# Attention stage: maxima transposed between the last key and the last feature scores and placed by one transfer; log loads issued by SyncE; lift argument ahead of the last masking

## The edit

The two right-hand stair operands become one buffer of [P, HEADS, 2, P], whose row 0 takes the maxima of both sides by one transfer; `stair_prev_l` is turned so that its row 0 is the one of ones. SyncE issues the loads of the logs. TensorE transposes the maxima (and makes the products of the state) ahead of the last feature scores instead of behind them. ScalarE copies the maxima ahead of the last exponential, and makes `qf_high` behind it. VectorE makes the lift argument ahead of the last masking.

```diff
@@ -876,8 +876,8 @@
                 ident_strips = sb("ident_strips", [P, PER_G, STRIP], BF16, scope)
                 stair_own_l = sb("stair_own_l", [P, P], BF16, scope)
                 stair_prev_l = sb("stair_prev_l", [P, P], BF16, scope)
-                stair_own_r = sb("stair_own_r", [P, HEADS, P], BF16, scope)
-                stair_prev_r = sb("stair_prev_r", [P, HEADS, P], BF16, scope)
+
+                stair_r = sb("stair_r", [P, HEADS, 2, P], BF16, scope)
 
                 gmask = sb("gmask", [P, 2, P], BF16, scope)
 
@@ -961,7 +961,7 @@
                     def on_gpsimd(pool):
                         nc.gpsimd.memset(proj_bd[:, :, :], 0.0).then_inc(blank, 1)
                         zero = [(ident16, 0.0), (mask_q, 0.0), (triangles, 0.0), (ident_strips, 0.0), (stair_own_l, 1.0), (stair_prev_l, 1.0),
-                                (stair_own_r, 0.0), (stair_prev_r, 0.0), (gmask[:, 0, :], LOCAL_SHARE),
+                                (stair_r, 0.0), (gmask[:, 0, :], LOCAL_SHARE),
                                 (gmask[:, 1, :], 1.0), (low_rows, 1.0),
                                 ]
                         for buf, value in zero:
@@ -988,9 +988,9 @@
                             select(triangles[rows, 1, :], ALU.is_ge, MASKED, 0, [[-1, STRIP]], 1)
 
                         select(stair_own_l[:, :], ALU.is_ge, 0.0, 0, [[1, P]], -1)
-                        select(stair_prev_l[:, :], ALU.is_ge, 0.0, 0, [[-1, P]], 1)
-                        select(stair_own_r[:, :, :], ALU.not_equal, MASKED, -1, [[0, HEADS], [-1, P]], 1)
-                        select(stair_prev_r[:, :, :], ALU.not_equal, MASKED, 1, [[0, HEADS], [-1, P]], 1)
+                        select(stair_prev_l[:, :], ALU.is_ge, 0.0, P - 1, [[-1, P]], -1)
+                        select(stair_r[:, :, 0, :], ALU.not_equal, MASKED, -1, [[0, HEADS], [-1, P]], 1)
+                        select(stair_r[:, :, 1, :], ALU.not_equal, MASKED, -P, [[0, HEADS], [1, P]], 1)
 
 
                         select(gmask[:, 0, :], ALU.is_ge, 0.0, 0, [[1, P]], -1)
@@ -1482,10 +1482,22 @@
 
                             @block.sync
                             def _(sp):
+                                def load_logs(n):
+                                    if n > LAST:
+                                        return
+                                    wait(sp, kf32_ready, n)
+                                    sp.dma_start(log_blk[:, :, :],
+                                                  log_k[n:n + 1, :, :, :].rearrange("a p g q -> (a p) g q"))\
+                                        .then_inc(log_loaded, 16)
+
+                                for n in range(2):
+                                    load_logs(n)
                                 for n in range(NBLK):
                                     sp.wait_ge(max_rows_ready, n + 1)
-                                    sp.dma_start(stair_own_r[0:1, :, :], max_rows[:, :]).then_inc(max_placed, 16)
-                                    sp.dma_start(stair_prev_r[P - 1:P, :, :], max_rows[:, :]).then_inc(max_placed, 16)
+                                    sp.dma_start(stair_r[0:1, :, :, :], max_rows[:, :].unsqueeze(1).broadcast_to([HEADS, 2, P]))\
+                                        .then_inc(max_placed, 16)
+                                    load_logs(n + 2)
+                                sp.wait_ge(log_loaded, 16 * NBLK)
 
                             @block.tensor
                             def _(pe):
@@ -1669,7 +1681,7 @@
 
                                 def key_scores(n, g):
                                     if g == 0:
-                                        pe.wait_ge(max_placed, 32 * (n + 1))
+                                        pe.wait_ge(max_placed, 16 * (n + 1))
                                         pe.wait_ge(q_low_ready, n + 1)
                                         pe.wait_ge(kf_tok_ready, n + 1)
                                         wait(pe, f_ready, GROUPS * n)
@@ -1683,15 +1695,14 @@
                                         pe.wait_ge(p_ready, GROUPS * n + 3)
                                     dst = pairs[K_PAIR[g]]
                                     half, rows = divmod(g, 2)
-                                    stairs = ((stair_own_l, stair_own_r), (stair_prev_l, stair_prev_r))
+                                    stairs = (stair_own_l, stair_prev_l)
+                                    steps = stair_r[:, :, :, :].rearrange("p (g r) s q -> p g r s q", r=PER_G)
                                     last_side = sides(n)[-1]
                                     for bank in range(ROWS):
                                         for side in sides(n):
-                                            left, right = stairs[side]
-                                            steps = right[:, :, :].rearrange("p (g r) q -> p g r q", r=PER_G)
                                             nc.tensor.matmul(
                                                 dst[:, bank, :].rearrange("p (g s q) -> p g s q", s=2, q=P)[:, :, side, :],
-                                                left[:, :], steps[:, GS * half:GS * (half + 1), ROWS * rows + bank, :],
+                                                stairs[side][:, :], steps[:, GS * half:GS * (half + 1), ROWS * rows + bank, side, :],
                                                 start=(side == 0), stop=False)
                                     for side in sides(n):
                                         at = (n - side) % RING
@@ -1775,10 +1786,10 @@
                                         query_scores(s, 3)
                                     if before >= 0:
                                         key_scores(before, 3)
-                                        feature_scores(before, 3)
                                     if now:
                                         maxima_state(s)
                                     if before >= 0:
+                                        feature_scores(before, 3)
                                         weighted_probs(before, 1)
                                         weighted_features(before, 1)
                                 pe.wait_ge(p_ready, GROUPS * NBLK)
@@ -1795,14 +1806,6 @@
                                     wait(act, vq_product, n - 1)
                                     nc.scalar.activation(x_high[:, n % 2, :, :], xn_ch[:, :, n * P:(n + 1) * P], ACT.Copy)\
                                         .then_inc(x_high_ready, 1)
-
-                                def load_logs(n):
-                                    if n > LAST:
-                                        return
-                                    wait(act, kf32_ready, n)
-                                    act.dma_start(log_blk[:, :, :],
-                                                  log_k[n:n + 1, :, :, :].rearrange("a p g q -> (a p) g q"))\
-                                        .then_inc(log_loaded, 16)
 
                                 def key_exponentials(n):
                                     if n > LAST:
@@ -1857,6 +1860,8 @@
                                         .then_inc(qf32_ready, 1)
                                     wait(act, inc_product, added_until(n - 3))
                                     nc.scalar.activation(kf_tok[:, n % 3, :], dst[:, 1, :], ACT.Copy).then_inc(kf_tok_ready, 1)
+
+                                def high_features(n):
                                     act.wait_ge(qf32_ready, n + 1)
                                     wait(act, f_product, GROUPS * (n - 1))
                                     nc.scalar.activation(qf_high[:, n % 2, :, :], qf32[:, n % 2, :, :], ACT.Copy)\
@@ -1883,7 +1888,7 @@
 
                                 def place_maxima(n):
                                     act.wait_ge(max_turned, n + 1)
-                                    wait(act, max_placed, 32 * n)
+                                    wait(act, max_placed, 16 * n)
                                     nc.scalar.activation(max_rows[:, :], pairs[MAX_PAIR][:, 1, :].bitcast(BF16)[0:HEADS, 0:P],
                                                          ACT.Copy).then_inc(max_rows_ready, 1)
 
@@ -1901,11 +1906,9 @@
                                     nc.scalar.activation(sums[:, 1, :], ps_global[:, :], ACT.Copy).then_inc(global_kept, 1)
 
                                 high_x(0)
-                                load_logs(0)
                                 key_exponentials(0)
                                 high_key_features(0)
                                 high_x(1)
-                                load_logs(1)
                                 splits(0)
 
                                 for s in range(NBLK + 1):
@@ -1923,20 +1926,19 @@
                                     if now:
                                         splits(s + 1)
                                         turned_features(s)
+                                        place_maxima(s)
```

(7 more changed lines are left out.)

## What the kernel has to compute

```
q_prime, q_ls = features(q, proj)     # exp(log features - max) + 1e-4
k_prime, k_ls = features(k, proj)
kv = cumsum(k_prime[..., None] * v[..., None, :], axis=-3)
global_out = einsum('bhlm,bhlmd->bhld', q_prime, kv)
global_qk = (q_prime @ k_prime.T * SCALE + mask), negative entries set to 0
l_scores = q @ k.T * SCALE + mask     # mask: keep j <= i and j >= i - WINDOW
log_norm = logaddexp(logsumexp(l_scores),
                     log(q_prime . cumsum(k_prime) - sum(global_qk)) + q_ls + k_ls)
g_prime_scale = exp(q_ls + k_ls - log_norm)
out = (softmax(l_scores - log_norm) - global_qk * g_prime_scale) @ v
      + global_out * g_prime_scale
x = x + out @ out_w.T + out_b
```

## Baseline

| | before |
|---|---|
| median of 3 runs | 1278.48 us |
| lowest, highest | 1276.79, 1279.26 us |
| time of the profiled execution | 1281.49 us |
| its span | 1279.6 us |
| mean granted TensorE clock over the span | 0.939 |
| TensorE matmul busy | 1111.4 us (87%) |
| VectorE busy | 797.0 us (62%) |
| ScalarE busy | 709.5 us (55%) |
| GpSimd busy | 233.3 us (18%) |

### Profiler output for the unedited kernel

The page is one execution under the profiler, slowest core; times in us unless marked ns, Lnnn a source line. Parts: engine busy times, 40 slices in busy tenths (PEclk is TensorE's granted clock), DMA queues, the critical chain, the costliest instruction groups (busy, mean ns, idle before and its releaser), DMA issues. The chain is left out here.

```text
span 1279.6 us, 42798 instructions
## 1 busy us (share of the span) xinstructions
PE 1111.4 (87%) x18238; PEld 761.0 (59%) x18238; DVE 797.0 (62%) x1878; ACT 709.5 (55%) x1450; POOL 233.3 (18%) x278
## 2 busy tenths in 40 slices
PE   5999855895899999999999799999999998699984
PEld 3454423342577777777777577777777776445442
DVE  6386887463456666666666556656656664339586
ACT  4677865253444554554544544554554553577787
POOL 3100000002322322322322322322322320000000
PEclk9999887797789999999999889999999998799987
DMA  6000000143000000000000000000000000000011
GB/s 196 1 1 1 2 0 1 33 146 101 10 20 12 12 20 12 12 20 12 12 20 11 11 19 11 12 20 12 12 19 12 12 12 3 0 1 1 17 50 66
DMA packets 38458, 30.20 MB, mean 24 GB/s; under 512 B 8064, under 2 KB 34048, under 8 KB 38272
## 3 DMA queue, kind: packets, MB, share of 16 engines
q1 hardware_dynamic: 33664, 19.10, 5.0%
q10 hardware_dynamic: 4608, 8.39, 2.2%
HBM read 14.64 MB, written 12.58 MB: 21 GB/s over the span
## 5 line engine op out<-in xcount | busy, mean ns | idle before, releaser
L2026 DVE TENSOR_TENSOR feats<-pair,gmask 128x1024 f32<-128x1024 f32 x120 | 147.0, 1225 | 132.8 <-PE pair L1624 132.2
L1877 ACT ACTIVATE probs<-pair 128x1024 f32<-128x1024 f32 x120 | 122.3, 1019 | 68.1 <-PE pair L1702 68.1
L2006 DVE TENSOR_REDUCE neg_max<-pair 128x4 bf16<-128x640 f32 (+1 forms) x128 | 104.2, 814 | 78.7 <-PE pair L1576 71.9
L434 PE MATMUL ffn_ps<-ffn_act,packed 128*128 128x512 f32 x192 | 100.8, 650 | 0.0
L396 PE MATMUL ffn_ps<-xn_ch,packed 128*128 128x512 f32 x192 | 93.1, 608 | 0.0
L1624 PE MATMUL pair<-qf_high,kf_high 32*128 32x128 f16 x992 | 91.8, 218 | 0.7 <-ACT kf_tok L1859 0.7
L1624 PE MATMUL pair<-qf_high,kf_low 32*128 32x128 f16 x992 | 91.7, 217 | 0.0
L1624 PE MATMUL pair<-qf_low,kf_high 32*128 32x128 f16 x992 | 91.7, 217 | 0.0
L1845 ACT ACTIVATE q_tok<-q_tok 128x256 f32<-128x256 f32 x32 | 13.4, 418 | 138.1 <-DVE q_tok L1965 138.1
L1692 PE MATMUL pair<-stair_own_r,stair_own_l 128*128 128x256 bf16 x256 | 65.0, 284 | 27.7 <-ACT probs L1877 19.4
L1837 ACT ACTIVATE k_lowhigh<-k,low_rows 128x512 f16<-128x512 f32 x32 | 23.1, 722 | 96.5 <-DVE k L1951 96.5
(11 more groups left out here) (278 smaller groups left out, 3088.7 us busy)
## 6 DMA issues: line engine op xcount, KB each, us to landing
log_k<-logs_sb SPq DMA_DIRECT2D x8, 1024.0 KB, 5.4
log_blk<-log_k ACTq DMA_DIRECT2D x32, 256.0 KB, 2.7
x_tok<-L_attn_x_dram SPq DMA_DIRECT2D x8, 512.0 KB, 8.3
out_dram<-ffn_finals SPq DMA_DIRECT2D x8, 512.0 KB, 2.8
qkv_rows<-L_attn_Wqkv_w_dram SPq DMA_DIRECT2D x1, 768.0 KB, 4.9
packed<-ffn_packed_dram SPq DMA_DIRECT2D x1, 581.5 KB, 4.9
stair_own_r<-max_rows SPq DMA_DIRECT2D x32, 4.0 KB, 2.0
stair_prev_r<-max_rows SPq DMA_DIRECT2D x32, 4.0 KB, 2.0
```

Source lines behind the costliest of these rows:

```text
L434: nc.tensor.matmul(ps2[:, :], w2[:, k, :], act1[:, k, :], start=(k == 0), stop=(k == MCH - 1)).then_inc(l2_done, 1)
L1877: nc.scalar.activation(probs[:, g, :, :, :].rearrange("p h s q -> p (h s q)"), src.rearrange("p h s q -> p (h s q)"), ACT.Exp)\
L2006: nc.vector.tensor_reduce(neg_max[:, GS * half:GS * (half + 1), ROWS * rows:ROWS * (rows + 1)] .rearrange("p g b -> p b g"), pairs[Q_PAIR[ ...
L2026: m = nc.vector.tensor_tensor(feats[:, g, :, :, :].rearrange("p h s q -> p h (s q)"), src.rearrange("p h s q -> p h (s q)"), flat(gmask[:, ...
```

## Timing with the edit

The edit cost 0.56% of the run time.

| | before | after |
|---|---|---|
| median, first measurement | 1278.48 us (5 runs) | 1286.52 us (5 runs) |
| lowest, highest | 1276.79, 1281.07 | 1283.77, 1287.18 |
| ratio, 95% interval | | 1.0056, 1.0038 to 1.0074 |
| profiled execution: time, span | 1281.49, 1279.6 us | 1284.62, 1282.9 us |
| mean granted TensorE clock | 0.939 | 0.948 |

The change makes the kernel slower by about 0.6%. The profiled executions differ by 3.1 us only, the medians by 8.0; the table of stretches at the end of the experiments shows where two executions of one kernel differ.

A forecast was written before the change was run, and what follows sets the result against it. TensorE was taken as close to its limit in a steady stage, busy 21.89 of 23.40 us. About +15 us from 28 stages, less 3 to 5 us at the edges, made +11 us: 1290 us, within 1277 to 1298.

The forecast's parts named there:

- the mask path: End of each stage: VectorE's last mask and the weighted features start 0.5 to 0.55 us later, 28 stages, about +15 us.
- the edges: Where TensorE waited for placement of the maxima: one transfer for two and an earlier copy give back 3 to 5 us.
- the last exponential: End of each stage on ScalarE: pushed back behind the copy of the maxima, expected to stay under the mask's shift.
- the log loads by SyncE and the lift argument: Loads that ran beside ScalarE's work, and lift argument moved into VectorE's idle time: both give nothing.
- The 10.2 us of waits: TensorE's waits ended by the transfers that place the maxima, 8 times, 10.2 us in all.
- The sum: Whole kernel: about +15 us from the stages, less 3 to 5 us at the edges, makes +11 us, 1290 us.
- The route by which the time could have ended on the other side: ScalarE and VectorE catch up before the next stage's second key scores; only the edge gain stays, 1274 us.

The follow-up runs named there:

- the second: Kernel before and changed kernel, both unchanged, timed and profiled again: changed 1286.18 us median of 10 runs against 1280.15 us of 13, ratio 1.0044.

## Afterwards

### Why the prediction was right: the mask path, with two sizes off and another cause at the edges

The main cause of the slower kernel is that TensorE transposes the maxima and makes the state products (0.41 us from the start of the transposition to the first feature score, 0.49 us with the slower hand-over ahead of it) ahead of the last feature scores. VectorE's mask of those scores ended 0.1 us before the products that read it; it now starts 0.52 us later, and each steady stage grew from 23.69 to 24.17 us. With that reordering of TensorE as the only edit the stage was 24.18 us and the kernel 0.97% slower (0.63 to 1.30). With it and ScalarE's reordering taken out of the changed kernel the stage was 23.69 us and the kernel as fast as before (ratio 0.9987, 0.9965 to 1.0010).

Point by point:

- That the mask sets the shift and that nothing behind it absorbs it: right. The forecast was 0.50 to 0.55 us in each of 28 stages, +15 us. Measured are 0.48 us in each of the 26 stages away from the edges, 12.5 us. About half of it is the transposition alone: with only the transposition ahead of the feature scores and ScalarE's order as before, the stage was 23.92 us, 0.23 us longer than before. In the first pair of profiles these stages differ by 12.1 us (338.89 less 332.49, and 290.43 less 284.77), as the kernel before lost 0.4 us in one of them to a disturbance of its own.
- That the last exponential, pushed behind the copy of the maxima, stays under the same shift: right. It is a path of its own, though, close under the mask: with the state products put behind the feature scores, and ScalarE's order left as changed, the stage fell only to 23.96 us, held by that exponential, 0.27 us late. With ScalarE's order put back as well it fell by another 0.04 us only, to 23.92 us, where the transposition holds it. All of TensorE's order put back with ScalarE's left as changed was not measured.
- That the log loads by SyncE and the lift argument give nothing: not shown one by one, but together with the single transfer they left the steady stage at 23.69 us.
- The edges: the forecast was that 3 to 5 us come back where the pipeline starts and where it crosses from one batch to the next, as TensorE waits less for the transfers that place the maxima (one in place of two, and behind an earlier copy). This term was mis-sized, and its mechanism was not the one that gave the time. The 10.2 us of waits that it started from count the weight loads with the matmuls; the matmuls alone waited 6.2 us before and 1.9 us after. Across the batch edge, two stages, 5.3 and 5.5 us came back in two pairs of profiles (52.72 and 53.00 us before, 47.45 and 47.47 after), 0.7 us more over the first two blocks. But TensorE's idle time at the batch edge did not fall (6.8 and 7.0 us); other waits took the place of that for the placement. What shrank is the time at the low clock: the mean granted clock over the edge was 0.81 before and 0.93 after. Nor did the gain need the single transfer: with TensorE's new order as the only edit, and still two transfers, the edge was 47.59 us, and with the single transfer but both old orders 50.19 us.
- The clock at that edge: before, TensorE waited 2.35 us in one piece for the transfers and was then granted 0.50 of its clock, the lower level of 1.2 GHz, for the next 10 us; after, the fall near the same place left a mean of 0.78 over 5 us and 0.87 over the next 5, so only part of these was at the lower level. The Trainium skill says of this, in "TensorE: Matmul & The Clock Gate", Part 1, that the clock is gated by how busy the engine has recently been, and that the gate has two states, full rate and half. The trace agrees: TensorE was busy 1.51 us of the 4 us ahead of those 10 us, and their level was 0.50. The length of one wait doesn't order the falls, though. In the edge's first fall the kernel before had waits of 1.12 and 1.24 us and was granted 0.50 over 4 us and 0.88 over the next 4; the changed kernel had a wait of 2.06 us and was granted 0.58 and then 1.00. How the idle time has to lie for the clock to stay up stays open.
- The sum: 12.5 us less 6 gives 6.5 us; measured 8.0 us in the first comparison and 6.0 us in the second (ratios 1.0056 and 1.0044), forecast 11. Both terms erred in the same direction: the cost came out smaller and the gain larger than forecast.

The route by which the time could have ended on the other side, that ScalarE and VectorE catch up before the next stage's second key scores, did not occur: the wait there was 0.7 us in both kernels, and the chain that ends in it begins with the copy of the sums, which waits for the late products (4.44 us from that copy to these key scores before, 4.46 us after).

What stays open: with only the state products put back behind the feature scores, a kernel whose steady stage is 0.21 us shorter than the changed one's had a median of 1289.13 us, where the changed one had 1286.5 and 1286.2 us in other comparisons. Its feed-forward net behind the attention, the same code, took 214.79 us in place of 211.53, at a granted clock of 0.90 in place of 0.93; with ScalarE's order put back as well it took 217.58 us at 0.88. Differences of totals below some 5 us between these kernels are not ordered by the edits.

### What to carry to other kernels

Before a short piece of work is moved ahead of another on the busiest engine, look at who reads the second one's result and how long that reader had been done when it was needed: 0.5 us of matmuls that cost nothing behind the feature scores cost 0.48 us a stage ahead of them, because the mask ended only 0.1 us before it was needed. Look also for the path next under it, here an exponential with half the delay, and look at what the clock does around the waits of TensorE as well: the 5.3 us at the batch edge came with no less idle time. Where the total swings by 5 us with the clock, the length of a stage that repeats many times settles in a single profile what the totals do not.

### What the runs showed of the hardware

- A lone full-height matmul among row-tiled ones costs more than itself. The transposition (128 by 16) between the key scores (32 rows) and the feature scores (32 rows) put 0.30 us between matmuls that otherwise follow at 0.06 us. The Trainium skill, "TensorEngine Tiling (Array Packing)", Key Properties, has it that changing the tiling mode drains the engine; the 0.15 us on either side agree with that.
- A wait of 2.35 us on TensorE at the batch edge was followed by 10 us at half the clock. With as much idle time, but spread otherwise, the edge was 5.3 us shorter, more than that wait itself. A longest single wait doesn't tell how long the clock stays down: behind one of 2.06 us it was 0.58 over 4 us and then full again.
- The clock can fall in a steady stage too. Two profiles of the kernel before agreed to 0.01 us in most stages, and one of them had a single stage 3.3 us longer than the other's (27.10 against 23.83 us); in it the clock was 0.50 over 4 us, where the longest wait ahead was 0.83 us. So a single stage of a single profile proves nothing.
